# Edge indices, first table and phase ends in another order, in a four-layer graph network on one core

**Profile.** How to read it: one execution, slowest core, us unless ns; L and a number is a source line. 1 busy time by engine, 2 the same in 40 slices (tenths; PEclk the granted TensorE clock), 3 DMA queues, 4 the chain that set the end, 5 groups by cost and what they waited for, 6 DMA issues and landing times. The chain is left out here.

```text
span 4505.3 us, 53247 instructions
## 1 busy us (share of the span) xinstructions
PE 2503.2 (56%) x13164; PEld 2231.5 (50%) x13164; DVE 1969.7 (44%) x4501; ACT 2154.4 (48%) x5585; POOL 3299.8 (73%) x3337
## 2 busy tenths in 40 slices
PE   3444556666566665666656666566763333333343
PEld 3444455556456554655546555456652333323333
DVE  4121155555555555555555555666662222221111
ACT  3434356665556655565556665566654454510000
POOL 5777767777677776777767777777775777757776
PEclk7555567777677776777767776676665555555555
DMA  6333222222222222222222222222221222212221
GB/s 135 92 97 97 76 63 68 67 70 57 61 68 69 69 57 63 66 70 67 57 64 67 70 68 54 64 69 67 67 54 42 55 57 55 55 43 55 57 56 53
DMA packets 193619, 297.21 MB, mean 66 GB/s; under 512 B 81669, under 2 KB 116194, under 8 KB 193302
## 3 DMA queue, kind: packets, MB, share of 16 engines
q0 software_dynamic: 106496, 219.17, 18.9%
q10 hardware_dynamic: 33974, 57.75, 4.4%
q1 hardware_dynamic: 52832, 16.73, 1.5%
HBM read 272.15 MB, written 21.27 MB: 65 GB/s over the span
## 5 line engine op out<-in xcount | busy, mean ns | idle before, releaser
L608 POOL DMA_INDIRECT rows<-table,staged_src x3328 | 3298.8, 991 | 1196.2 <-issue 890.1
L780 PE MATMUL pD<-scatter,msg 128*128 128x80 f32 x4160 | 757.9, 358 | 712.3 <-PEq L778 712.2
L780 PEld LDWEIGHTS pD<-scatter,msg 128*128 128x128 f32 x4160 | 715.2, 267 | 785.1 <-issue 785.0
L701 PE MATMUL pD<-scatter,rows 128*128 128x80 f32 x2496 | 572.0, 424 | 684.5 <-PEq L693 407.4
L772 PE MATMUL pC<-fw,hidden 128*128 (+1 forms) x4160 | 812.6, 371 | 181.2 <-PEq L770 179.7
L701 PEld LDWEIGHTS pD<-scatter,rows 128*128 128x128 f32 x2496 | 545.6, 331 | 707.3 <-issue 707.2
L772 PEld LDWEIGHTS pC<-fw,hidden 128*128 128x128 f32 x4160 | 757.2, 279 | 217.3 <-issue 216.6
L918 ACT ACTIVATE scatter<-onehot,c_e 128x80 f32<-128x80 bf16 x2080 | 549.4, 346 | 589.4 <-ACTq L916 589.4
L1351 DVE TENSOR_TENSOR msg<-msg,rows 128x512 f32<-128x512 f32 x520 | 337.0, 689 | 728.6 <-DVEq L1148 710.7
L1144 DVE COPY staged_src<-src_i 128x8 int32<-128x8 int32 x416 | 72.5, 174 | 691.4 <-DVEq L1156 691.4
L951 ACT ACTIVATE hidden<-hidden 128x512 f32<-128x512 f32 x520 | 327.5, 630 | 62.3 <-ACTq L843 1.6
(11 more groups left out here) (197 smaller groups left out, 1791.4 us busy)
## 6 DMA issues: line engine op xcount, KB each, us to landing
rows<-table,staged_src POOLq DMA_INDIRECT x3328, 2.5
basis<-basis_d ACTq DMA_DIRECT2D x130, 256.0 KB, 2.8
table<-node_rows SPq DMA_DIRECT2D x66, 128.0 KB, 1.8
msg<-in_edge_weight_dram ACTq DMA_DIRECT2D x54, 128.0 KB, 3.1
basis_d<-basis ACTq DMA_DIRECT2D x26, 256.0 KB, 3.8
hidden<-in_edge_weight_dram ACTq DMA_DIRECT2D x48, 128.0 KB, 3.2
table<-node_rows SPq DMA_DIRECT2D x11, 132.0 KB, 2.3
out_dram<-node_rows SPq DMA_DIRECT2D x11, 128.0 KB, 1.8
```

What stands on the lines that cost most here:

```text
L608: pool.indirect_dma_start(out=rows[:, s, j, 0:width], out_offset=None, in_=tab[:, :], in_offset=bass.IndirectOffsetOnAxis(ap=staged_src[:, ...
L701: mm = pe.matmul(sum_ps, rows[:, g % RING, j, 0:D], scatter[:, g % 2, j, :], start=(j == 0), stop=(j == CH - 1))
L780: mm = pe.matmul(sum_ps, msg_of(g, h)[:, c * D:(c + 1) * D], scatter[:, g % 2, HALF * h + c, :], start=(h == 0 and c == 0), stop=(h == 1 a ...
```

**Starting point.**

| what | us |
|---|---|
| median of three runs | 4510.42 |
| the profiled execution's own time | 4507.14 |
| its span in the profile | 4505.3 |
| GpSimd busy | 3299.8 (73%) |
| TensorE, ScalarE, VectorE busy | 2503.2, 2154.4, 1969.7 |
| first gather begins | 39.40 |
| last gather begins | 4495.65 |
| ScalarE's last table store of the first block is issued | 27.59 to 28.00 |
| VectorE ends its part of the first block | 32.39 |
| VectorE sets `agg` to zero, in the second block | 40.28 to 43.07 |
| last conv: its last node block is stored | from 3407.64 |
| gated phase: its last node block is stored | from 3971.14 |

**Reference program.**

```python
# x: 3125 x 128; 53125 edges (src, dst, weight), sorted by dst
h = relu(layernorm(x));  x = x + segment_sum(weight * h[src], dst) @ W0.T + b0        # first phase
h = relu(layernorm(x))
for i in range(5):                                                                   # five convs
    W = (ssp(ssp_in(rbf(weight) @ fw1[i] + fb1[i])) @ fw2[i] + fb2[i]) * C(weight)
    agg = segment_sum((h @ lin1[i])[src] * W, dst) / max(deg, 1)
    h = layernorm(h + ssp(agg) @ lin2[i] + lin2_b[i]) * ln_g[i] + ln_b[i]
x = x + h
h = relu(layernorm(x))                                                               # gated phase
alpha = tanh((h @ w_dst)[dst] + (h @ w_src)[src] + gate_b)
x = x + segment_sum(h[src] * (alpha * d[dst] * d[src] * weight), dst)
h = relu(layernorm(x));  x = x + segment_sum(h[src], dst) @ W3.T + b3                # last phase
```

**Patch.**

1. SyncE loads the destination rows first and without a wait for the pads, then the source indices; each has a semaphore of its own. VectorE works out the window starts ahead of the first statistics.
2. The first normalisation is done in two parts of 15 and 10 tiles. ScalarE applies mean and scale at once while it writes `table_rows`, and issues the table's stores in between; before, ScalarE subtracted the mean and VectorE multiplied. The wait for the stores is in the second block.
3. The 20 weight loads move to SyncE's part of the second block, ahead of its relays of gathered rows. Two large memsets (`deg`, `agg`) go from VectorE to GpSimd, ahead of the gathers.
4. `node_h` is doubled. At the end of the last conv the sums of the last group are added before MID's output is made, and the dot products with the destination half of the gate (`gate_dots`) come behind the stores of the last two blocks.
5. In the gated phase VectorE adds the sums of the group before and builds the next one-hot ahead of the wait for the gate. At its end ScalarE makes both halves of the last gate first and then the state of MID. A table load is placed ahead of each block's ReLU.
6. `b3` is added per block in the last phase, before the wait for TensorE.

```diff
             def _(sp):
+                load(dst_row[0:GROUPS - 1, :], ..., dst_rows_loaded)
+                ...
                 sp.wait_ge(pads_set, 1)
-                load(dst_row[0:GROUPS - 1, :], ...)
-                ...
-                edges(dst_i, a["dst"])
-                edges(src_i, a["src"])
+                edges(src_i, a["src"], src_loaded)
+                edges(dst_i, a["dst"])
                 edges(w_e, a["edge_weight"])
-                ... the 20 calls of load_weight, now in the second block, ahead of phase(0, ...)
             def _(act):
                 ...
-                for b in range(BATCHES):
-                    centre_relu(act, table_rows, b, centred)
-                guess_power(act, rstd[:, :], var[:, :], -0.5)
-                written_by_vector(act)
+                first_guess(act, 0)
+                act.wait_ge(shift_full, 1)
+                act.sem_inc(shift_full, -1)
+                first_rows_of(act, 0)
+                first_rows_of(act, 1)
+                first_guess(act, 1)
+                first_rows_of(act, 2)
+                act.wait_ge(shift_full, 1)
+                act.sem_inc(shift_full, -1)
+                first_rows_of(act, 3)
+                first_rows_of(act, 4)
+        def first_rows_of(act, b):
+            own = own_of(act, act_own)
+            for k, t in enumerate(tiles_in(b)):
+                ins = act.activation(tiles(table_rows, b)[:, k, 0:D], x[:, t, :], ACT.Relu, bias=neg_mean[:, t:t + 1],
+                                     scale=rstd[:, t:t + 1])
+            own(ins)
+            write_table(act, b)
             def _(pool):
                 ...
+                pool.memset(deg[:, :], 0.0)
+                pool.wait_ge(spans_spread, 1)
+                pool.memset(agg[:, :], 0.0).then_inc(degs_set, 1)
             def _(dve):
                 ...
-                dve.memset(deg[:, :], 0.0)
                 ...
+                dve.wait_ge(dst_rows_loaded, 16 * 3)
+                dve.tensor_reduce(least[:, :], dst_row[:, :], AX, ALU.min)
+                ...
+                first_statistics(dve, 0)
+                ...
+                first_deviations(dve, 0)
+                first_statistics(dve, 1)
+                ...
+                first_deviations(dve, 1)
 # gated phase, VectorE
                         for g in range(GROUPS - 1):
-                            gated_sums(g, 0, CH)
                             if g > 0:
                                 sums_of(g - 1)
                                 dve.sem_inc(gate_free, 1)
                             own(match(onehot[:, (g + 1) % 2, :, :], g + 1))
+                            gated_sums(g, 0, CH)
                             for b in done(g - 1):
                                 gated_block(b)
                         g = GROUPS - 1
+                        sums_of(g - 1)
                         gated_sums(g, 0, HALF)
-                        sums_of(g - 1)
-                        gated_block(MID)
                         gated_sums(g, HALF, CH)
+                        gated_state(MID)
                         sums_of(g)
+                        node_deviation(MID)
+                        gated_rows(MID)
                         gated_block(END)
 # gated phase, ScalarE
                         else:
                             gate_weights(g, 0, HALF)
+                            act.wait_ge(gathered_last, 1)
+                            act.sem_inc(gathered_last, -1)
+                            gate_weights(g, HALF, CH)
                         for b in done(g - 1):
-                            node_relu(b, node_h[:, :, :], x2)
+                            act.preload_act_table_set("natural_log_exp_and_others")
+                            node_relu(b, node_h[:, b % 2, :, :], x2)
                             node_guess(b)
-                    act.wait_ge(gathered_last, 1)
-                    act.sem_inc(gathered_last, -1)
-                    gate_weights(GROUPS - 1, HALF, CH)
 # end of the last conv, VectorE
                         conv_mean(MID)
+                        if last:
+                            node_deviation(PRE)
+                            gate_rows(PRE)
+                            gate_dots(PRE)
                         ...
                         messages(g, 0)
-                        if last:
-                            node_deviation(PRE)
-                            gate_rows(PRE)
                         ...
                         if last:
-                            node_deviation(MID)
-                            conv_out(MID)
                             add_sums(g)
                             conv_mean(END)
+                            node_deviation(MID)
                             conv_value(END)
+                            conv_out(MID)
                             conv_state(END, last)
                             ...
                             gate_rows(END)
+                            gate_dots(MID)
+                            gate_dots(END)
 # last phase, VectorE
-                own(dve.tensor_tensor(x2[:, :, :], x2[:, :, :], over_tiles(b3[:, :], TILES), ALU.add))
 ...
                     block_free(b)
+                    new = node_rows[:, b % 2, 0:size(b), 0:D]
+                    own(dve.tensor_tensor(new, x2[:, block_tiles(b), :], over_tiles(b3[:, :], size(b)), ALU.add))
                     linear_in()
-                    dve.tensor_tensor(node_rows[...], of_block(node_ps, b), x2[...], ALU.add).then_inc(tab_full, 1)
+                    dve.tensor_tensor(new, new, of_block(node_ps, b), ALU.add).then_inc(tab_full, 1)
```

More of the change, by code:

```diff
@@ L144, in build @@
         node_T = sb("node_T", [P, 2 * P])
-        node_h = sb("node_h", [P, 2, D])
+        node_h = sb("node_h", [P, 2, 2, D])
         node_dot = sb("node_dot", [P, 2, D])
@@ L191, in build @@
         deg_sum_ps = pC[:, 0:WIN]
+        dst_rows_loaded = sem("dst_rows_loaded")
+        src_loaded = sem("src_loaded")
         edges_loaded = sem("edges_loaded")
+        degs_set = sem("degs_set")
+        shift_full = sem("shift_full")
         x_loaded = [sem(f"x_loaded{b}") for b in range(BATCHES)]
@@ L312, in own_of, with first_statistics, first_deviations, first_guess @@
             return own
-        def statistics(dve, state, b):
+        HALVES = (slice(0, FIRST[3]), slice(FIRST[3], TILES))
+        def first_statistics(dve, n):
             own = own_of(dve, dve_own)
-            for t in tiles_in(b):
-                ins = dve.bn_stats(stats[:, t, :], state[:, t, :])
+            for b in range(BATCHES):
+                if HALVES[n].start <= FIRST[b] < HALVES[n].stop:
+                    dve.wait_ge(x_loaded[b], 16 if b < BATCHES - 1 else 32)
+                    for t in tiles_in(b):
+                        ins = dve.bn_stats(stats[:, t, :], x[:, t, :])
             own(ins)
-            for t in tiles_in(b):
+            for t in range(TILES)[HALVES[n]]:
                 ins = dve.bn_aggr(mv[:, t, :], stats[:, t, :])
-            return ins
-        def inverse_root(dve, root, arg):
+            own(ins)
+            own(dve.tensor_scalar(var[:, HALVES[n]], mv[:, HALVES[n], 1], EPS, None, ALU.add))
+            dve.sem_inc(var_full, 1)
+        def first_deviations(dve, n):
             own = own_of(dve, dve_own)
-            dve.sem_inc(var_full, 1)
             dve.wait_ge(guess_full, 1)
             dve.sem_inc(guess_full, -1)
-            tmp = newton[:, :]
+            part = HALVES[n]
+            tmp, root = newton[:, part], rstd[:, part]
             own(dve.scalar_tensor_tensor(tmp, root, -0.5, root, ALU.mult, ALU.mult))
-            own(dve.tensor_tensor(tmp, tmp, arg, ALU.mult))
+            own(dve.tensor_tensor(tmp, tmp, var[:, part], ALU.mult))
             own(dve.scalar_tensor_tensor(root, tmp, 1.5, root, ALU.add, ALU.mult))
[L335 to L340, removed]
+            own(dve.scalar_tensor_tensor(neg_mean[:, part], mv[:, part, 0], -1.0, root, ALU.mult, ALU.mult))
+            dve.sem_inc(shift_full, 1)
+        def first_guess(act, n):
             own = own_of(act, act_own)
@@ L343, in guess_power @@
             act.sem_inc(var_full, -1)
[L344 to L357, removed]
-            for k, t in enumerate(tiles_in(b)):
-                ins = act.activation(tiles(dst, b)[:, k, 0:D], x[:, t, :], ACT.Relu, bias=neg_mean[:, t:t + 1])
-            ins.then_inc(done, 1)
-        def scaled_table(dve):
-            for b in range(BATCHES):
[L365 to L368, removed]
+            own(act.activation(rstd[:, HALVES[n]], var[:, HALVES[n]], ACT.Ln))
+            act.activation(rstd[:, HALVES[n]], rstd[:, HALVES[n]], ACT.Exp, scale=-0.5).then_inc(guess_full, 1)
+        def first_rows_of(act, b):
+            own = own_of(act, act_own)
+            for k, t in enumerate(tiles_in(b)):
+                ins = act.activation(tiles(table_rows, b)[:, k, 0:D], x[:, t, :], ACT.Relu, bias=neg_mean[:, t:t + 1],
```

(71 more changed lines are left out.)

10 lines of the change are left out of this document (1 added, 9 removed).

**Forecast.** GpSimd's gathers were taken to bound the kernel. Savings of 7 + 2 + 3 + 7.5 = 19.5 us took it from 4510.4 to 4491 us, with a range of 4482 to 4501 us.

**Effect.** Faster: a run takes 0.7% less time than it did.

The changed kernel took 4479.67 us (median of four runs, 4474.97 to 4484.29); the kernel before, beside it, 4509.86 us. The ratio is 0.993, 95% interval 0.9916 to 0.9944: 30.2 us less, where 19.5 were forecast. The profiled execution took 4474.97 us, its span is 4473.2 us.

The account below looks back on a forecast made before the run.

Parts of the forecast that it names:

- four terms: Start 7 us, second gather 2 us, last conv 3 us, gated phase 7.5 us: 19.5 us less in sum.
- and stretched gathers: Inside a phase GpSimd never waits for a buffer, so only the waits and stretched gathers can move the end.
- The wait behind the gated phase: Second half of the last gate made at once; last store near 3963.5 us, not 3971.14: 7.5 us less.
- The start: First gather at 32.5 us, not 39.40: ScalarE's first rows at 15.5 us, 25 tiles, seven issues; 7 us less.
- The memset: Second gather, 3.33 us while VectorE zeroed `agg`, should take about 1 us without that memset; 2 us less.
- The end of the last conv: GpSimd's 39.84 us wait: dot products behind stores, last sums while MID's deviation is pending; about 3 us less.
- The weights beside the gathers: First phase: weights arrive about 10 us later, absorbed by ten buffers holding over 100 us of gathers.

**Why the kernel came out faster than forecast.**

The forecast was right in its direction and too small: 19.5 us where 30.2 were measured, and 4491 us where the kernel took 4479.67. It was made of four terms: three waits and one stretched gather, the second of all. The step that failed: the forecast said that only waits "and stretched gathers" can move the end, and then put the stretched gathers inside the gated phase at nothing, without a reason. That missing term measured 11.0 us, the largest of all. Between the two traces the time fell by 32.1 us (30.2 between the medians): the four terms came to 16.4 us where 19.5 were forecast, and what had no term gave 15.7 us, these 11.0, 3.05 in the last phase and 1.6 in the convs.

**The main cause.** GpSimd's gathers set the pace of the kernel, one every 1.25 us. A gather that starts while VectorE runs an elementwise operation of two tensors in SBUF grows by what is left of it, less 0.13 us (0.39 us left gave a gather of 1.21 us in place of 0.94). In the gated phase VectorE runs two such operations of 0.82 us for each group of eight gathers, the build of the one-hot and its multiplication by the gate. In the kernel before they lengthened the phase's gathers by 17.7 us, in the changed kernel by 7.0 us, and the phase's gathers went from 536.9 to 525.9 us, 11.0 of the 32.1 us between the two traces. That the second SBUF input of the build does it was shown in the kernel before with only the window numbers of the build read from PSUM: same order, same length of the operation, and the phase took 527.2 us, the kernel 4500.2 us (4509.9 before). That the place in the beat does it, and not the new order, was shown in the changed kernel with the build held back by 0.6 us: 540.4 us for the phase, in one run.

**What moved the operations.** One part is shown: a table load ahead of each block's ReLU on ScalarE takes 0.7 us from the chain to the next gate. Put alone into the kernel before, that one line gave a phase of 527.7 us and a kernel of 4501.9 us. It isn't the only part, as the changed kernel without that line still has 530.6 us. With the line and VectorE's old loop order it has 528.1 us, so the new loop order isn't needed for most of the gain; whether it alone would give some was not run. The forecast named table loads only at the phase's end.

**The wait behind the gated phase** was forecast at 7.5 us less and came out at 8.1 us less (26.55 to 18.41 us). The mechanism was right: the second half of the last gate, made at once, starts 2.3 us behind the last gather in place of 9.0. That the size fits is in part luck. With all of the change but the table load the wait was 23.1 us, 3.4 us less than before; the load then took off another 4.7 us. The forecast counted the two loads of the last block but one. The last block had two more, and they are gone as well: from its ReLU to its store it was 5.2 us (3965.95 to 3971.14) and is 2.5 us (3939.11 to 3941.60). The load does nothing for this wait without the new order: alone in the kernel before it left 27.0 us, and the changed kernel with the old order at the phase's end has 27.1 us.

**The start** was forecast at 7 us less and gave 4.2 us (39.40 to 35.23 us). The mechanism was right, since the first block of the program now ends with ScalarE and not with SyncE's weight loads. ScalarE's first rows began at 17.77 us and not at 15.5, as VectorE waited 3.0 us for the destination rows, which are now ahead of the statistics. From there to the end of the last store's issue it took 14.4 us where the sum had 14.5, but by luck: 25 tiles with a scale and a bias took 10.15 us, 0.41 us each, where the sum had the 0.31 us of an operation with a bias alone, and the seven issues took 2.8 us in all where the sum had up to 6.3. The first gather came 3.1 us behind that issue, where 2.5 were forecast. No run took a part of this back alone; it is read from the two traces.

**The memset** of `agg` beside the second gather was forecast at 2 us, and the first phase's gathers took 2.2 us less: the second gather, which started in that memset, went from 3.33 to 0.94 us. No run moved the memset alone.

**The end of the last conv** was forecast at 3 us less and gave 1.9 us (39.84 to 37.94 us): the last block's store was issued 37.0 us behind the last gather and is now issued 35.1 us behind it. No run took this part back alone, so which of its two moves gave less than expected stays open.

**The last phase** had no term and gave 3.05 us, 2.35 of it at its first gather. It is the same mechanism: VectorE used to add the last bias to all nodes at once just ahead of the phase, and the first gather started in that. In the kernel before:

```profile
3973.14 3.49 DVE L1541 TENSOR_TENSOR x<-x,b 128x3200 f32<-128x3200 f32 x1
3973.93 3.52 POOL L608 DMA_INDIRECT rows<-table,staged_src  x1 [26.55 <-POOLq L606]
```

The bias is now added per block, and that gather takes 1.17 us.

**The weights beside the gathers** were absorbed, as forecast: GpSimd's longest pause between two gathers of the first phase was 0.31 us, and these gathers took 527.1 us. The stretch of the five convs, where the change does nothing but at the last end, differs by 1.6 us in all: 2.9 us less in the gathers, which is within what the gathers of one conv differ by in kernels whose edits come later (543.4 to 546.4 us), and 1.4 us more in the waits ahead of the convs, for which no run gives a reason.

**What to carry to other kernels.**

Where GpSimd's indirect gathers set the pace, list VectorE's operations with two SBUF inputs and look at where each starts in the gather's beat; what reaches over a gather's start is time on the critical path, though VectorE is busy for only 44% of the span. Reading one input from PSUM took the cost of the one-hot builds away (9.7 us of the phase here), while a reordering or a table load elsewhere moves it by luck of the beat, either way. When a change shifts the timing inside such a phase, give the forecast a term for it and a wider range.

The largest cost of this kind is untouched by the change. In the kernel before, what gathers took over 945 ns adds up to 157 us over all phases, and the five convs hold 125 us of it. Of these, 57 us stand at 22 gathers that start in an operation over all nodes, like this one at the start of the second conv:

```profile
1147.40 3.49 DVE L1530 TENSOR_TENSOR y<-x,mv 128x3200 f32<-128x3200 f32 x1
1147.69 4.02 POOL L608 DMA_INDIRECT rows<-table,staged_src  x1 [15.95 <-POOLq L606]
```

**What the runs showed of the hardware that was not expected.**

- A gather is blocked only at its start: with the build or multiplication ending d us after the gather's start it took 0.945 + d - 0.13 us (d of 0.39, 0.33 and 0.54 us gave 1.21, 1.14 and 1.36 us), and one under way kept its 0.94 us. In the changed kernel three gathers that started within 0.04 us of such an operation's start kept it too, and there VectorE's operation took 0.87 to 0.89 us in place of 0.82.
- Two SBUF inputs aren't needed for it where VectorE runs fast: an operation with one input, 3280 elements in 1.87 us, lengthened a gather from 0.94 to 2.46 us, with 1.66 us of it left. A memset of 3280 elements with 2.27 us left gave a gather of 3.33 us, 0.25 us more than the sum above.
- The lengthening feeds back: with the builds 0.6 us later they cost gathers 12.5 us in place of 5.4, and the multiplications, to which nothing was done, 8.4 us in place of 1.4. At one place it can be followed: a gather 0.39 us longer moved the start of a later one from 3691.44 to 3691.83 us, into the multiplication of 3691.74, and it took 1.55 us.
- A table load took 1.28 us; it began 0.02 us after the ReLU before it (3710.22 us in the kernel before), and the next activation began 0.02 us after it (3711.54 us). The Trainium skill, in "ScalarE: Activation LUTs", section "What ACT_TABLE_LOAD costs", adds a drain of about 1380 ns to each switch; the load agrees, the drain isn't seen here.
